# VectorE's order within a step: the last attention's stages moved ahead of the front's pieces and the selection

## What was changed

In each step VectorE issues the due stages of the last attention first, and only then the piece of the front, the selection part and the late piece of the front; the codes and the bars stay last. No instruction is added, removed or altered, and the other engines' programs are as before.

```diff
             def body(i):
                 for t in range(STEPS):
                     u, j = t // UNIT_STEPS, t % UNIT_STEPS
-                    step = t // 2 if t % 2 == 0 and t // 2 <= 26 and valid(i + 2) else None
-                    if step is not None and step not in LATE_FRONT:
-                        front(i + 2, step)
-                    if valid(i + 1):
-                        select(i + 1, u, j)
-                    if step is not None and step in LATE_FRONT:
-                        front(i + 2, step)
                     b, stage = t // BACK_STEPS, t % BACK_STEPS
                     if b > 0:
                         if valid(i):
                             back(i, b - 1, stage + BACK_STEPS)
                     elif valid(i - 1):
                         back(i - 1, BACKS - 1, stage + BACK_STEPS)
                     if valid(i):
                         back(i, b, stage)
+                    step = t // 2 if t % 2 == 0 and t // 2 <= 26 and valid(i + 2) else None
+                    if step is not None and step not in LATE_FRONT:
+                        front(i + 2, step)
+                    if valid(i + 1):
+                        select(i + 1, u, j)
+                    if step is not None and step in LATE_FRONT:
+                        front(i + 2, step)
                     if valid(i + 1):
                         codes(i + 1, t // 16, t % 16)
                     g, d, k = dense_at(i, t + 2)
                     if k % 2 == 0 and valid(g):
                         bars_for(g, d, k)
                 carry(i)
```

## What the kernel has to compute

```python
h = _L0_tok_ref(x, ...)                                  # front
h = h + _L0_attn_ref(_layernorm(h), ...)
h = h + _L0_ffn_ref(_layernorm(h), ...)
h = h + _L1_attn_ref(_layernorm(h), ...)
h = h + _L1_ffn_ref(_layernorm(h), ...)
...
def _L1_ffn_ref(x, Wq_pk, pk_keys, Wq, keys_table, values_table, Wo):
    ...
    q = (x @ Wq).reshape(b, n, HEADS, DIM) * DIM ** (-0.5)
    kv_scores, indices = _pk(x, Wq_pk, pk_keys)          # selection: top 16 of 64 x 64 keys, softmax
    ...
    k = jnp.einsum('bnhk,bnhkd->bnhd', kv_scores, keys_table[ind])
    v = jnp.einsum('bnhk,bnhkd->bnhd', kv_scores, values_table[ind])
    sim = jnp.einsum('bihd,bjhd->bhij', q, k)            # last attention
    ...
    attn = jax.nn.softmax(sim, axis=-1)
    out = jnp.einsum('bhij,bjhd->bhid', attn, v)
    ...
    return out @ Wo
```

## Where the time went without the edit

| | |
|---|---|
| median of 3 runs | 13410.31 us (13409.8 to 13428.6) |
| profiled execution, its own time | 13413.44 us |
| span of its trace | 13411.6 us |
| granted TensorE clock, mean | 0.898 of full speed |
| busy PE (matmul) / DVE / POOL / ACT | 11085.9 / 9703.7 / 8773.5 / 7347.5 us |
| chain that ended last | PE 48%, DVE 29%, issue 11%, DVEq 6%, ACT 5% |

### Its profile

How to read it: one execution, slowest core, us unless ns; L and a number is a source line. 1 busy time by engine, 2 the same in 40 slices (tenths; PEclk the granted TensorE clock), 3 DMA queues, 4 the chain that set the end, 5 groups by cost and what they waited for, 6 DMA issues and landing times.

```text
span 13411.6 us, 274905 instructions
## 1 busy us (share of the span) xinstructions
PE 11085.9 (83%) x54665; PEld 7591.7 (57%) x55683; DVE 9703.7 (72%) x47162; ACT 7347.5 (55%) x23105; POOL 8773.5 (65%) x8651
## 2 busy tenths in 40 slices
PE   5888888888888888888888888888888888888888
PEld 3555555555555555555555555555555555555555
DVE  5777777777777777777777777777777777777776
ACT  3555555555555555555555555555555555555555
POOL 4766666666666666666666666666676666666666
PEclk8988899899898898988989988889888998889898
DMA  4443434344343443434443444344434443443443
GB/s 113 102 100 98 102 97 102 97 101 100 97 102 97 102 100 100 100 98 100 100 100 100 101 99 103 98 100 101 100 100 100 99 103 98 101 100 100 102 99 89
DMA packets 1313854, 1340.32 MB, mean 100 GB/s; under 512 B 276201, under 2 KB 1139405, under 8 KB 1278989
## 3 DMA queue, kind: packets, MB, share of 16 engines
q1 hardware_dynamic: 1034268, 761.16, 22.4%
q0 software_dynamic: 277744, 558.79, 17.2%
HBM read 1241.17 MB, written 77.74 MB: 98 GB/s over the span
## 4 chain that ended last, share of the span: by engine, by line
PE 48%; DVE 29%; issue 11%; DVEq 6%; ACT 5%; ACTq 0%; DMA 0%; SPq 0%; POOL 0%
PE dense_ps L1321 16%; PE pair_ps L1310 5%; PE kv_ps L1344 5%; DVE tile_store L985 4%; PE pair_ps L1308 4%; PE turn_ps L1390 3%; PE turn_ps L1373 2%; DVE onehot L925 2%; DVE onehot L922 2%; DVE bars L844 2%; DVE pos L860 2%; DVE rest L862 2%; DVE tile_store L980 2%; PE turn_ps L1386 1%; DVEq L921 1%
## 5 line engine op out<-in xcount | busy, mean ns | idle before, releaser
L466 POOL DMA_INDIRECT rows<-in_kv_table,row_index x8192 | 8324.1, 1016 | 4351.0 <-issue 3081.6
L1321 PE MATMUL dense_ps<-pair_weight,table 128*128 128x256 f32 x16384 | 4806.6, 420 | 0.7 <-ACT pair_weight L654 0.7
L654 ACT ACTIVATE pair_weight<-pair_ps 128x512 f32<-128x512 f32 x4096 | 2441.0, 596 | 2842.4 <-PE pair_ps L1310 2745.4
L1321 PEld LDWEIGHTS dense_ps<-pair_weight,table 128*128 128x128 f32 x16384 | 3113.1, 211 | 364.6 <-ACT pair_weight L654 1.7
L674 ACT ACTIVATE rows<-rows,weight 128x128 f32<-128x128 f32 x8192 | 2806.2, 394 | 15.8 <-DMA rows<-in_kv_table,row_index 6.0
L1310 PE MATMUL pair_ps<-tile_store,sel 96*128 96x256 bf16 x8192 | 1712.5, 293 | 148.3 <-issue 129.9
L844 DVE TENSOR_TENSOR bars<-rankB,countB 128x1024 bf16<-128x1024 bf16 x2048 | 1404.5, 686 | 37.3 <-issue 10.1
L1308 PE MATMUL pair_ps<-bars,barred 128*128 128x512 bf16 x3078 | 1304.2, 424 | 52.1 <-issue 38.2
L1310 PEld LDWEIGHTS pair_ps<-tile_store,sel 96*128 96x128 bf16 x8192 | 858.4, 105 | 657.8 <-issue 192.4
L1344 PE MATMUL kv_ps<-C,rows 128*128 128x128 f32 x8192 | 1176.1, 290 | 0.0
L1344 PEld LDWEIGHTS kv_ps<-C,rows 128*128 128x128 f32 x8192 | 996.9, 149 | 155.1 <-issue 104.2
(11 more groups left out here) (204 smaller groups left out, 16870.3 us busy)
## 6 DMA issues: line engine op xcount, KB each, us to landing
tile_store<-z_dram SPq DMA_DIRECT2D x512, 512.0 KB
tile_store<-piece_dram SPq DMA_DIRECT2D x2048, 96.0 KB
rows<-in_kv_table,row_index POOLq DMA_INDIRECT x8192
rankB<-code_dram SPq DMA_DIRECT2D x2048, 64.0 KB
countB<-code_dram SPq DMA_DIRECT2D x2048, 32.0 KB
piece_dram<-pieces SPq DMA_DIRECT2D x256, 192.0 KB
code_dram<-code SPq DMA_DIRECT2D x256, 64.0 KB
emb<-in_emb,index_cur POOLq DMA_INDIRECT x390
```

What stands on the lines that cost most here:

```text
L466: return nc.gpsimd.indirect_dma_start(out=dst, out_offset=None, in_=table, in_offset=bass.IndirectOffsetOnAxis(ap=index, axis=0))
L654: nc.scalar.activation(pair_weight[:, k % 2, :], pair_ps[k % 2][:, :], ACT.Exp).then_inc(pair_weight_ready, 1)
L1321: last = mm(dense_ps[:, 0:COLS], table[:, d, 2 * k + jh, :], pair_weight[:, k % 2, COLS * jh:COLS * (jh + 1)], start=(k == 0 and jh == 0), ...
```

## Forecast, written ahead of the run

The bound alternates: TensorE sets the pace in most steps, but waits for the PSUM copies in VectorE's long ones. 2.6 + 0.6 - 0.9 - 1.0 = 1.3 us per iteration, times 62, about 80 us: 13490 us (13200 to 13640).

## Measured

The kernel now needs 3.7% more time.

| | before | after |
|---|---|---|
| median of 3 runs | 13410.31 us | 13910.59 us (13908.06 to 13931.65) |
| ratio | | 1.0373 (95% interval 1.0350 to 1.0397) |
| profiled execution | 13413.44 us | 13931.65 us |
| granted TensorE clock, mean | 0.898 | 0.880 |

A forecast was written before the change was run, and what follows sets the result against it.

The forecast's parts named there:

- the largest stall in the forecast: Step 16: the copy goes first, xn ends 2.6 us later, and TensorE stalls by that.
- the rotation adds no work: VectorE's step: the change adds and removes no work, it only rotates the order of the step.
- the late normalising pieces: Steps 16 and 42: TensorE needs xn at the end of the same step; stalls of 2.6 and 0.6 us per iteration.
- The delay itself: Step 16: copy at about 6776.6, xn at 6780.4, 2.6 us later than before.
- the gain: Per iteration: 0.9 us kept at the loop's restart, plus 1.0 us for shorter waits for b_probsT elsewhere.
- the waits for the copies mostly shift: VectorE's long stretches: the same work still lies between two copies a few steps apart, so the wait mostly shifts.
- a gain of 0.9 us: Loop's restart: copy freed from about 4.2 us of work, but the variance now follows it; 0.9 us per iteration kept.
- passes a late variance on: Loop's restart: ScalarE, in order, waits for the variance behind the copy before feeding the next scores; lowers the gain to 0.9 us.

## Looking back

### Why the prediction was right in its sign and wrong in its size

The change put the last attention's stages first in each of VectorE's steps, ahead of the front's pieces and of the selection. The forecast was 13490 us, 0.6% slower; measured were 13910.59 us, ratio 1.0373. That the sign was right is in part luck: the largest stall in the forecast did not show where it was expected, and the time went to waits and to a clock that the forecast put at nothing.

The main cause of the 500 us: VectorE works through its pieces in order, and its selection parts (3.1 us at step 14), which used to run ahead of the last attention's copies, now run between these copies and short pieces that TensorE and ScalarE want soon: the bars (masks for TensorE), the rows that the front normalises late in a step (xn, x), the front's variances, and resid, a remainder for the codes of the dense heads. TensorE's waits for the two PSUM copies that the change brought forward fell by 729 us (990.7 to 261.9), but its waits for bars, qhT (the queries, which ScalarE copies), xn and x, b_probs (the softmax, by ScalarE) and the loop's restart grew by 987 us, and TensorE ran more often at half clock, so that the same matmuls took 255 us more. With all of the front's pieces put back ahead of the last attention the ratio fell from 1.0373 to 1.0138, and with the codes and bars also ahead of the selection, so that the selection came last of all, the kernel took 13273.18 us, 0.9879 times the kernel before. So it isn't the order of last attention and selection that costs, but what was left behind them.

- Right: that the rotation adds no work. The matmul records are the same 54665, and VectorE is busy 9736.8 us where it was busy 9703.7.
- The step that failed: the forecast let only the late normalising pieces cost anything, 2.6 us per iteration at step 16 and 0.6 us at step 42, and, but for the variance at the loop's restart, put every other piece behind the copies at nothing without a reason. The delay itself was right (xn ends 3.7 us behind the copy's start, forecast 3.8), but TensorE's wait for xn at step 16 did not grow by 2.6 us, it fell from 1.19 to 0.74: TensorE came late itself, after waiting in the same step 3.03 us for b_probs (1.68 before) and 2.43 us for bars (none before). Only with the bars moved early did the wait for xn show there, with 3.38 us. At step 42 it grew from 0.76 to 0.90 us, and at step 50, which the forecast does not mention, from 0.08 to 2.15: that step was 1.8 us long before the change, and TensorE wanted xn at its end. Steps 15 to 18 cost 5.84 us per iteration all the same, through b_probs, bars and the clock.
- Mis-sized: the gain. The forecast held that the waits for the copies mostly shift, and kept 1.9 us per iteration. In steps 13 and 14, 29 and 30, 61 and 62, where TensorE waits for headT, 8.3 us per iteration were gained; all other steps together lost 16.4.
- At the loop's restart the forecast kept a gain of 0.9 us, what the earlier copy gives less what the variance costs through ScalarE. That exchange was there: the wait for the copy fell by 2.82 us, the one for qhT rose by 1.55. But bars (1.03 us) and the restart itself (0.68 us more) came on top, and steps 63 and 0 lost 0.9 us.
- Left out: the bars. They are needed two steps on and followed the last attention at once; behind a selection part of 3 us they come late. TensorE's wait for them went from 13.1 to 382.6 us. With the bars alone moved right behind the last attention the changed kernel got slower, from 1.0373 to 1.0587 times the kernel before: 0.69 us more then stood ahead of xn and of what ScalarE wants, and the 2.43 us saved on bars at the head of step 16 came back as a wait for xn at its end (3.38 us where it was 0.74). With late normalising alone ahead of the last attention it came to 1.0205, with both to 1.0048. The stalls stand one behind another, so each is worth its full price only once the next is gone.
- Half seen: that ScalarE, in order too, passes a late variance on to the attention's scores. It was counted at the loop's restart alone. It also happens with the variance of step 14 (TensorE's wait for b_probs in step 16: 1.68 us per iteration before, 3.03 after), and at step 41 through the codes' resid, where TensorE waits 1.81 us for qhT:

```profile
7098.08 0.42 ACT L508 ACTIVATE pieces<-resid 128x256 bf16<-128x256 f32 x1 [0.72 <-DVE resid L972]
7098.41 0.25 ACT L508 ACTIVATE qhT<-turn_ps 64x128 f32<-64x128 f32 x1
...
7098.80 0.30 PE L1372 MATMUL turn_ps<-C,kvT 128*128 128x128 f32 x1 [1.81 <-ACT qhT L508]
```

  qhT does not read resid; it stood behind it in ScalarE's queue. The codes, resid among them, follow the selection in both kernels; new is that TensorE gets there sooner and waits. Before the change TensorE waited at this place 1.42 us for b_probsT instead, so bringing that copy forward gained nothing. The Trainium skill, "TensorE: Matmul & The Clock Gate", in the row on engine queue depth, calls the queues of ScalarE and VectorE strict FIFOs; this stretch of the trace agrees, with the 0.72 us for resid ahead of qhT.
- Not priced at all: the clock. At step 50, where TensorE stood idle 2.17 us, the granted clock was 1.00 up to the end of that stall, in the 3.3 us behind it 0.56, and four dense matmuls took 1.92 us instead of 1.03. Over the kernel the mean granted clock went from 0.898 to 0.880, and the same matmuls took 255 us longer, half of the loss.

How much of the clock's share belongs to which stall was not separated. The remaining 1.7 points between the kernel with both pieces early (1.0048) and the one with the selection last (0.9879) come with further moves at once, the rest of the front ahead of the last attention and the codes ahead of bars and selection; they were not run one by one.

### What to carry to other kernels

In an in-order engine that serves several others, order a step's pieces by when somebody waits for the result, the long piece that nobody waits for soon last: here that one move, the selection to the end, took 1.2% off, while moving the urgent copies to the front but leaving the other short pieces behind the long one cost 3.7%. Before bringing one piece forward, list everything that thereby comes behind it, with the step in which each is wanted and that step's own length, not the average. A wait that an edit removes is worth only the distance to the next wait in the same step.

### What was not expected of the hardware

TensorE's busy time for the same matmul records went with the granted clock: 10905.3 us with the selection last, 11085.9 before, 11340.5 after the change, at a mean clock of 0.914, 0.898 and 0.880. It did not go with TensorE's idle time in all, which was 2366.7, 2325.7 and 2589.3 us: the kernel with the best clock, traced on another chip, was idle a little longer than the kernel before. After the stall of 1.81 us at step 41 a stretch of 10.2 us ran at nearly half clock; TensorE was busy for 9.29 us of it:

```profile
7098.80:7109.00 10.20, 9.29 (x27) 6.05 (x29) 6.17 (x42) 4.35 (x13) 7.76 (x9) 0.52 0.32 85
```

The Trainium skill, "TensorE: Matmul & The Clock Gate", in the part on the HAM clock gate, names two states of that gate, 1.2 and 2.4 GHz; the stretches here agree, with granted clocks of 0.50 (7020.00 to 7024.00 us) and 1.00 (7132.00 to 7136.00 us), and means between them where a stretch holds a change.
